# Two of four layer norms take their statistics on ScalarE, and the last two batches' second-attention tiles get new places and a second bank

### What does this kernel compute?

```python
# x: (16, 100, 256), ctx: (16, 361, 256); 16 heads of 16; every layernorm is (x - mean) / sqrt(var + 1e-5)
def xattn0(x, ctx):           # L0: top-32 attention
    Q, K, V = heads(x @ Wq.T + bq), heads(ctx @ Wk.T + bk), heads(ctx @ Wv.T + bv)
    s = Q @ K.T / 4
    top, idx = top_k(s, 32)                       # per head and query, of 361 keys
    return merge(softmax(top) @ V[idx]) @ Wo.T + bo
def moe(x):                   # L0: 8 experts, hidden 352, top 2 by sigmoid(x @ gate.T) + bias
    routed = sum of 2: (bf16) square(relu((x * score) @ w_up.T)) @ w_down.T
    return routed + square(relu(x @ shared_up.T)) @ shared_down.T
def xattn1(x, ctx):           # L1: full attention with rotary embedding on Q and K
    Q, K, V = rope(heads(x @ Wq1.T)), rope(heads(ctx @ Wk1.T)), heads(ctx @ Wv1.T)
    return merge(softmax(Q @ K.T / 4) @ V) @ Wo1.T
def ffn1(x):                  # L1: x and weight in blocks of 32, scaled and rounded to the FP6 e2m3 grid
    return dequant(mx_fp6(x)) @ dequant(mx_fp6(weight)).T + bias

x = x + xattn0(layernorm(x), ctx)      # norm 0
x = x + moe(layernorm(x))              # norm 1
x = x + xattn1(layernorm(x), ctx)      # norm 2
x = x + ffn1(layernorm(x))             # norm 3
```

### Which lines change?

For the first norm of steps 0 to 14 and the fourth norm of steps 3 to 15, ScalarE adds up each row in a Copy pass with an accumulated output, GpSimd turns the sum into the negated mean, ScalarE adds up the squares of row minus mean in a second pass, and GpSimd computes the factor and normalises. The transposes of the normed rows of the first norm move from tick 11 to 13, and its queries from tick 12 to 14. The tiles of batch 14 from the seventh on begin two or four ticks later, those of batch 15 two ticks later. For both batches every other tile is transposed into bank S0b instead of TB. The tail work of steps 17 and 18 stands four ticks later. In step 18 VectorE does the fourth norm's last pass and the scaling itself, and outside steps with a selection the rounding to the grid takes seven joined operations instead of ten.

```diff
+        LATER = {6: 2, 7: 4, 8: 4, 9: 4, 10: 4, 11: 4, 12: 4}
+        def begins(b, t):
+            if b == BATCH - 2:
+                later = LATER.get(t, 0)
+            else:
+                later = 2 if b == BATCH - 1 else 0
+            return TICKS * (b + 2) + SECOND + 2 * t + later
+        def on_act(st, n):
+            return FIRST_STEP < st.off < BATCH
+        def tail_shift(st):
+            return 4 if st.off > BATCH else 0
-            return S0[0] if alone(b) and t % 2 else S1
+            return S0[0] if alone(b) and alt(b, t) else S1
+        def turn_bank(use, b, t):
+            return S0[1] if use == "pt1" and alone(b) and alt(b, t) else TB
...
TensorE:
-            def transposes(st, use, src, n):
-                T.wait_free(pe, st, use)
+            def transposes(st, use, b, src, n):
+                ps = turn_bank(use[0], b, use[1])
+                if use[0] == "pt1" and alone(b) and (b.off, use[1]) != (BATCH - 2, 0):
+                    wait(pe, T.free, T.before(st, use) - 1)
+                else:
+                    T.wait_free(pe, st, use)
...
-                    wait(pe, e1_ready, b.n(NT, max(t - 1, 0)))
+                    wait(pe, e1_ready, b.n(NT, t - 1 if (b.off, t) != (BATCH - 2, 0) else 0))
...
-                    if k == 11:
+                    if k == 13:
                         pe.wait_ge(xn_ready[0], prep.n(1, 1))
                         transposed(B, PB, st, "xn0T", XN[0])
+                    if k == 11:
                         values(A, PA, st, "v0_1", "wv0", 1, ctxT).then_inc(A.full, 1)
-                    if k == 12:
+                    if k == 14:
                         queries0(st, prep)
...
ScalarE:
+            def row_sum(n, b, x):
+                nc.scalar.activation(XN[n][:, :], x, ACT.Copy, accum_out=rowsum[:, n:n + 1]).then_inc(sum_ready[place(n)], 1)
+            def row_squares(n, b, x, count):
+                act.wait_ge(mean_ready[place(n)], count)
+                nc.scalar.activation(XN[n][:, :], x, ACT.Square, bias=minus_mean[:, n:n + 1], accum_out=sqsum[:, n:n + 1]).then_inc(sq_ready[place(n)], 1)
...
+                if tail and on_act(st, 3):
+                    if k == 9:
+                        B.wait_read(act, st, "out1")
+                        row_sum(3, tail, X3[:, :])
+                    if k == 10:
+                        row_squares(3, tail, X3[:, :], tail.n(1, 1))
+                if prep and on_act(st, 0):
+                    if k == 9:
+                        act.wait_ge(x_loaded, prep.n(16, 16))
+                        row_sum(0, prep, X[prep.par][:, :])
+                    if k == 11:
+                        row_squares(0, prep, X[prep.par][:, :], prep.n(1))
...
VectorE (h is half a tick):
-                        layer_stats(X3[:, :], 3)
-                    if h == 19:
+                        if not on_act(st, 3):
+                            layer_stats(X3[:, :], 3)
+                    if h == 19 + d and not on_act(st, 3):
                         layer_mv(3)
+                    if h == 20 + d and st.off == LAST_STEP:
+                        dve.wait_ge(rstd_ready, 1)
+                        nc.vector.tensor_scalar(XN[3][:, :], X3[:, :], mv[:, 3, 0:1], rstd[:, 3:4], ALU.subtract, ALU.mult).then_inc(xn_ready[3], 1)
...
-                    if 36 <= h < 41 and not att0:
+                    if 40 <= h < 47 and not att0:
...
-                        on_grid(nc.vector, link, linked, marks, QW, TOK, DM, xd_ready, range(2 * (h - 36), 2 * (h - 35)))
+                        joined_grid(h - 40)
...
-                if prep:
+                if prep and not on_act(st, 0):
                     if h == 16:
...
                         layer_stats(X[prep.par][:, :], 0)
...
GpSimd:
+            def mean_of(n, count):
+                gp.wait_ge(sum_ready[place(n)], count)
+                nc.gpsimd.tensor_scalar(minus_mean[:, n:n + 1], rowsum[:, n:n + 1], -1.0 / DM, 1.0, ALU.mult, ALU.mult).then_inc(mean_ready[place(n)], 1)
+            def norm_of(x, n, count):
+                gp.wait_ge(mean_ready[place(n)], count)
+                gp.wait_ge(sq_ready[place(n)], count)
+                m = link(nc.gpsimd.tensor_scalar(rstd[:, n:n + 1], sqsum[:, n:n + 1], 1.0 / DM, 1e-5, ALU.mult, ALU.add))
+                linked(m)
+                m = link(nc.gpsimd.tensor_tensor(rstd[:, n:n + 1], rstd[:, n:n + 1], minus_half[0:TOK, :], ALU.pow))
+                linked(m)
+                nc.gpsimd.tensor_scalar(XN[n][:, :], x, minus_mean[:, n:n + 1], rstd[:, n:n + 1], ALU.add, ALU.mult).then_inc(xn_ready[n], 1)
...
+                    if k == 10 and tail and on_act(st, 3):
+                        mean_of(3, tail.n(1, 1))
+                    if k == 10 and prep and on_act(st, 0):
+                        mean_of(0, prep.n(1))
...
+                        if on_act(st, 3) and k == 11:
+                            norm_of(X3[:, :], 3, tail.n(1, 1))
...
+                        if on_act(st, 0) and k == 12:
+                            norm_of(X[prep.par][:, :], 0, prep.n(1))
-                        if k in (14, 23):
+                        if k in (15, 23):
```

More of the change, by code:

```diff
@@ L83, with step_has @@
 FIRST_STEP, LAST_STEP = -1, 18
+def step_has(off, lag):
+    return 0 <= off - lag < BATCH
 def wait(eng, sem, value):
@@ L95, in __init__, with uses @@
     def __init__(self, full, free, plan, first=()):
-        self.full, self.free, self.plan, self.first = full, free, plan, [(u, -1) for u in first]
+        self.full, self.free, self.plan = full, free, plan
+        self.first = [(u, -1) for u in first]
+    def uses(self, step):
+        if callable(self.plan):
+            return self.plan(step)
+        return self.first if step.off == FIRST_STEP and self.first else self.plan
     def before(self, step, use):
@@ L101, in before @@
         for j in range(FIRST_STEP, step.off):
-            n += sum(0 <= j - lag < BATCH for _, lag in self.plan)
-        for u, lag in (self.first if step.off == FIRST_STEP else self.plan):
+            n += sum(step_has(j, lag) for _, lag in (self.plan(Step(j)) if callable(self.plan) else self.plan))
+        for u, lag in self.uses(step):
             if u == use:
                 break
-            n += 0 <= step.off - lag < BATCH
+            n += step_has(step.off, lag)
         return n
@@ L154, in attention_ffn_kernel @@
         mv = sb("mv", [TOK, 4, 2])
+        rowsum, minus_mean, sqsum = (sb(n, [TOK, 4]) for n in ("rowsum", "minus_mean", "sqsum"))
         rstd = sb("rstd", [TOK, 4])
@@ L227, in attention_ffn_kernel @@
         ct0_ready, ct1_ready, c0_turned, c1_turned = sem("ct0_ready"), sem("ct1_ready"), sem("c0_turned"), sem("c1_turned")
+        sum_ready, mean_ready, sq_ready = ([sem(f"{x}_ready{n}") for n in (0, 3)] for x in ("sum", "mean", "sq"))
         mv_ready = [sem(f"mv_ready{n}") for n in range(4)]
         xn_ready = [sem(f"xn_ready{n}") for n in range(4)]
+        rstd_ready = sem("rstd_ready")
         x1_ready, xb_ready, x3b_ready = sem("x1_ready"), sem("xb_ready"), sem("x3b_ready")
@@ L243, in pt0_of, with second, s1_of, e1_of @@
             return (k // 2 - 2, 0) if k % 2 and k > 3 else None
[L245 to L259, removed]
+        LATER = {6: 2, 7: 4, 8: 4, 9: 4, 10: 4, 11: 4, 12: 4}
[5 more added lines that the diff above has]
+            return TICKS * (b + 2) + SECOND + 2 * t + later
+        TILE_AT = {begins(b, t): (t, b) for b in range(BATCH) for t in range(NT)}
+        def second(st, k, behind):
+            at = TILE_AT.get(TICKS * st.off + k - behind)
+            return (at[0], st.off - at[1]) if at else None
+        def s1_of(st, k):
+            return second(st, k, 0)
+        def e1_of(st, k):
+            return second(st, k, 1)
+        def pt1_of(st, k):
+            return second(st, k, 2)
+        def on_act(st, n):
+            return FIRST_STEP < st.off < BATCH
+        def place(n):
+            return n // 3
         def alone(b):
             return b.off + 2 >= BATCH
-        plan_a, plan_b, plan_t = [], [], []
-        plan_a += [("k1a", 1), ("v1_0", 1), ("v1_1", 1), ("cx1T", 3), ("k0a", -1), ("xn1T", 1), ("sh_up", 1), ("v0_1", -1), ("q0", -1),
-                   ("k0b", -1), ("xeT0", 1)]
+        plan_a, plan_b = [], []
+        plan_a += [("k1a", 1), ("v1_0", 1), ("v1_1", 1), ("cx1T", 3), ("k0a", -1), ("xn1T", 1), ("sh_up", 1), ("v0_1", -1),
+                   ("k0b", -1), ("q0", -1), ("xeT0", 1)]
         plan_a += [(f"up{x}", 1) for x in range(len(UPS))] + [("xn2T", 1), ("q1", 1)]
@@ L270, in attention_ffn_kernel, with plan_t @@
                    ("moe", 1), ("xqT", 3), ("ff", 3)]
[L271 to L275, removed]
+        def plan_t(step):
+            plan = []
+            for k in range(TICKS):
+                if pt0_of(k):
+                    plan.append((("pt0", pt0_of(k)[0]), pt0_of(k)[1]))
+                if pt1_of(step, k):
+                    t, lag = pt1_of(step, k)
```

(84 more changed lines are left out.)

39 lines of the change are left out of this document (21 added, 18 removed).

### Where does the old version spend its time?

How to read it: one execution, slowest core, us unless ns; L and a number is a source line. 1 busy time by engine, 2 the same in 40 slices (tenths; PEclk the granted TensorE clock), 3 DMA queues, 4 the chain that set the end, 5 groups by cost and what they waited for, 6 DMA issues and landing times.

```text
span 1109.6 us, 26041 instructions
## 1 busy us (share of the span) xinstructions
PE 959.2 (86%) x8388; PEld 657.1 (59%) x8388; DVE 992.7 (89%) x3205; ACT 742.5 (67%) x1659; POOL 749.7 (68%) x1138
## 2 busy tenths in 40 slices
PE   5678899989999989989999999989998999888783
PEld 3345565666666666666666666666666666555541
DVE  4998898999999999999999999999999999994343
ACT  2656577676867777686867767686867767674531
POOL 3836665776868777777868777776868777666311
PEclk9677899999999999999999999999999999999976
DMA  7330100001010100001010100001010100000000
GB/s 230 100 89 18 32 18 19 19 15 39 15 39 15 36 18 21 21 15 39 15 40 15 36 19 10 30 15 40 15 37 18 36 18 7 18 15 22 9 1 7
DMA packets 25983, 33.84 MB, mean 30 GB/s; under 512 B 3538, under 2 KB 23290, under 8 KB 25850
## 3 DMA queue, kind: packets, MB, share of 16 engines
q1 hardware_dynamic: 25146, 31.91, 9.5%
q10 hardware_dynamic: 704, 0.27, 0.1%
HBM read 22.98 MB, written 1.64 MB: 22 GB/s over the span
## 4 chain that ended last, share of the span: by engine, by line
PE 49%; DVE 26%; issue 10%; ACT 8%; POOL 5%; DMA 1%; ACTq 0%; DVEq 0%; POOLq 0%; another core or an unknown queue 0%; SPq 0%
PE PA L462 15%; DVE V L1203 11%; DVE R L1224 10%; PE PB L462 10%; PE S L462 7%; PE TB L509 6%; PE C L462 3%; PE S0a L462 3%; DVE nb L1133 2%; PE S0b L462 2%; POOL XN L1275 2%; POOL WT L1306 1%; ACT XET L815 1%; ACT E L1004 1%; ACT HR L815 1%
## 5 line engine op out<-in xcount | busy, mean ns | idle before, releaser
L1224 DVE MATCH_REPLACE8 R<-V,R 128x361 f32<-128x361 f32 (+1 forms) x624 | 318.0, 515 | 0.0
L1203 DVE MAX8 V<-R 128x8 f32<-128x361 f32 (+1 forms) x624 | 299.7, 516 | 2.9
L1306 POOL TENSOR_TENSOR WT<-E,ER 128x361 f32<-128x361 f32 (+1 forms) x208 | 198.8, 961 | 88.6 <-ACT ER L846 86.3
L815 ACT ACTIVATE PT<-TB 128x384 f32<-128x384 f32 (+1 forms) x416 | 198.7, 478 | 89.3 <-PE TB L509 88.2
L462 PE MATMUL S<-K,QB 128*128 128x361 f32 (+1 forms) x424 | 163.5, 473 | 3.6 <-POOL QB L1280 3.6
L1133 DVE TENSOR_REDUCE nb<-S 128x1 f32<-128x361 f32 (+1 forms) x196 | 100.9, 515 | 44.3 <-PE S L462 44.2
L509 PE MATMUL TB<-ident_sb,E 128*128 128x128 f32 (+1 forms) x624 | 105.8, 279 | 29.8 <-ACT E L1004 21.0
L509 PE MATMUL TB<-ident_sb,WT 128*128 128x128 f32 (+1 forms) x624 | 107.2, 282 | 22.1 <-POOL WT L1306 19.6
L846 ACT ACTIVATE ER<-R,nb 128x361 f32<-128x361 f32 (+1 forms) x208 | 123.0, 595 | 3.9 <-DVE R L1224 3.9
L1004 ACT ACTIVATE E<-S,nb 128x361 f32<-128x361 f32 (+1 forms) x196 | 109.8, 560 | 21.1 <-DVE nb L1133 20.1
L509 PEld LDWEIGHTS TB<-ident_sb,E 128*128 128x128 f32 (+1 forms) x624 | 69.4, 142 | 68.0 <-issue 32.4
(11 more groups left out here) (173 smaller groups left out, 2162.0 us busy)
## 6 DMA issues: line engine op xcount, KB each, us to landing
ctxT<-in_ctxT SPq DMA_DIRECT2D x32, 361.0 KB, 3.2
KS<-KP SPq DMA_DIRECT2D x32, 180.5 KB, 2.2
PT<-in_w_up SPq DMA_DIRECT2D x4, 704.0 KB, 5.9
PT<-in_w_down SPq DMA_DIRECT2D x8, 256.0 KB, 3.9
Xin<-in_x SPq DMA_DIRECT2D x16, 100.0 KB
QR<-QR SPq DMA_DIRECT2D x32, 50.0 KB, 1.8
out<-X SPq DMA_DIRECT2D x16, 100.0 KB
PT<-in_w_down SPq DMA_DIRECT2D x8, 96.0 KB, 4.0
```

The source lines that it names most:

```text
L815: last = nc.scalar.activation(dst, src, func if bias is None else ACT.Identity, **({} if bias is None else {"bias": bias}))
L1203: ins = nc.vector.max(out=V8[0:n, q, r, :], in_=src)
L1224: ins = nc.vector.match_replace(out=r_of(t)[0:n, :], in_to_replace=V8[0:n, q, r, :], in_values=src, imm_value=GONE)
L1306: nc.gpsimd.tensor_tensor(WT[q][0:n, 0:KEYS], E[ebuf(b, t)][0:n, :], ER[q][0:n, :], ALU.subtract).then_inc(w0_ready, 1)
```

### How fast was the old version?

| what | us |
|---|---|
| median of 3 runs | 1110.32 (1109.85 to 1113.06) |
| the profiled execution's own time | 1111.47 |
| its span | 1109.6 |
| busy: PE, DVE | 959.2 (86%), 992.7 (89%) |
| busy: ACT, POOL | 742.5 (67%), 749.7 (68%) |

### Did it help?

Change in run time: +1.6%.

The changed kernel took 1128.45 us (median of 4 runs, 1125.82 to 1131.4) against 1110.09 us before; the ratio is 1.0164 with a 95% interval of 1.0145 to 1.0182. The forecast was 1090 us.

A forecast was written before the change was run, and what follows sets the result against it. The prediction took VectorE to set the pace of the steady steps. From 1110.3 us it took 10 us for the steps, 8 us for the end and 2 us for the last step, giving 1090 us, range 1077 to 1104 us.

The forecast's parts named there:

- that VectorE sets the pace: In the steady steps VectorE is the limit, busy 59.96 us of a 62 us window against TensorE's 56.60 us.
- 60% of the 16.1 us: Steady steps: of 28 x 0.574 = 16.1 us of statistics taken off VectorE, about 10 us was estimated to come through.
- that ScalarE has room, though it waits in order for the mean: Steady steps: ScalarE, busy 45.09 of 62 us, can take four more 100x256 passes per step, though waiting for GpSimd's mean.
- the way to a slower kernel: Steady steps: ScalarE's waits and added passes delay TensorE, 15 steps grow some 1.5 us each, about 1123 us; slower 0.07.
- The end: about 10 us forecast: End of the kernel: 8 us from batch 14's tiles and the second bank, plus about 2 us in the last step.
- the last step: Last step: normalising and scaling move from GpSimd to VectorE, and the grid takes seven operations instead of ten; about 2 us.
- batch 14's moved tiles and the second bank: End: three tiles fill TensorE's gap, and a second bank for turned weights spares waits on copies out; together 8 us.
- a gap of about 6 us: End: TensorE's time before the last batch's scores at 1054.73 us, to be filled by batch 14's last three tiles.
- the clock was not kept up as hoped: End: filling the gap should also keep the clock up, where the stretch after it had a granted clock of 0.80.

### Why was the prediction wrong?

**The main cause.** With the sums and squares on ScalarE, GpSimd finishes the first norm of a batch (norm 0; the fourth is norm 3) too late for TensorE. ScalarE's pass over the squares stands in its queue behind the copy HS, which waits for TensorE: GpSimd had the means at 538.65 and 539.04 us, the passes that use them began at 541.16 and 542.02 us. So GpSimd idles 2.31 us, where before it finished norm 0 and began norm 3. Then it runs HS (0.69 us), KS (1.72 us), norm 3, a difference and norm 0 one after the other, and TensorE's weight loads wait some 2.1 us in each step for the last (15.0 us in 7 records). A step grew from 62.67 to 64.7 us, and the steps together by 27.8 us, while the end of the kernel gained 7.6 us. With all statistics back on VectorE, and the rest of the change kept, the kernel took 1107.32 instead of 1128.45 us. With norm 0's alone back it took 1105.51 us, so norm 3's move costs nothing. With only KS moved out of GpSimd's way it took 1115.75 us. With both norms put ahead of HS and KS, norm 0 came in time (18.8 us after the attention's division, where TensorE loads its rows 19.9 us after it), but the kernel took 1138.19 us, since then the differences came last (TensorE's matmuls waited 15.7 us for them in the stretch from 430 to 920 us). In both orders something that TensorE needs is late behind the wait.

**The step that failed first: that VectorE sets the pace, and that 60% of the 16.1 us taken off it, about 10 us, come through.** None that can be told did. VectorE was the busiest engine, 59.96 of 62 us, and leaving the 1.15 us of these statistics out of every step, with nothing in exchange, left the step at 62.9 us and the time at 1106.61 against 1107.32 us. The chain of waits changes engines within a step. It is on VectorE in two stretches of some 10 and 7 us, and on TensorE and ScalarE for the some 35 us in which the statistics stood. Most of what VectorE saved there it waited for again at the next scores of the second attention (16.1 instead of 11.9 us in 7.8 steps). The chain for a single step of the kernel before had this; the forecast took the busy share of a window for the pace. The Trainium skill, page Perfetto Trace Analysis, section Identifying the Most-Contended Engine, calls the engine with the highest occupancy the one to optimize first; here the runs decide otherwise for work in this part of the step.

**The second: that ScalarE has room, though it waits in order for the mean.** It had room: its copy HS came 14.62 us after the attention's division before and after the change, and with norm 3 on it the step was 62.99 us, against 62.93 us without. For the mean it waited once in the whole trace of the changed kernel, 1.7 us. The forecast priced ScalarE's delay of TensorE at 1.5 us a step as the way to a slower kernel, about 1123 us, with a chance of 7%. That this comes near the 2.0 us a step and the 1128.45 us measured is luck: the delay was in GpSimd's queue, which needs the squares, and had the norms early in the step before. The forecast put nothing at GpSimd's side and didn't ask where in its queue the norms now stood, which the diff shows: norm 0's tick 9 became tick 12, behind a wait and 1.72 us of KS, for rows needed at tick 13.

**The end: about 10 us forecast.** From the last HS to the end it gained 7.6 us in the changed kernel and 9.3 us in the kernel with the end's changes alone. Of the forecast's parts, the last step gave 2.55 us against about 2, which leaves 5.1 us in the changed kernel where 8 were forecast for batch 14's moved tiles and the second bank; no run parts these two. The forecast read the time before the last batch's scores as a gap of about 6 us, but TensorE was already busy in it for 1.56 of 6.40 us, and its one long wait was 3.58 us, now 1.65. The stretch of low clock went from 14.3 us at a mean granted clock of 0.56 to 9.5 us at 0.64; the clock was not kept up as hoped. And the end's changes alone made the kernel no faster that can be told (1108.35 us, ratio 0.9974 to 1.0005). Its steps took 8.2 us more in the trace, some 2 of them because most steps were 0.25 to 0.3 us longer, and 5.6 in three steps at a mean granted clock of 0.97. Which of the small shifts in the steps makes them longer, and why the clock fell in these three, stays open.

### What carries over to other kernels?

Before work is taken off the busiest engine, follow the chain of waits through one period and see on which engine it is at that spot: an engine that is 97% busy may still have the removed work at a spot where another engine is last. Before work is handed to an engine with room, look at both queues it touches: the producer's, for what it waits on ahead of the new work, and above all the consumer's, which may lose the free time in which it did the follow-up.

### What did the runs show of the hardware?

The normalising pass on GpSimd over 100x256 numbers took 1238 ns as (x - mean) * factor and 554 ns as (x + minus_mean) * factor. The groups of the changed kernel:

```profile
L1403 POOL TENSOR_SCALAR XN<-X,mv,rstd 100x256 f32<-100x256 f32 x34 | 42.1, 1238 | 3.9
...
L1391 POOL TENSOR_SCALAR XN<-X,minus_mean,rstd 100x256 f32<-100x256 f32 x13 | 7.2, 554 | 1.4
```

The Trainium skill, page Perfetto Trace Analysis, section GPSIMD Engine Instruction, advises to take such times from the spacing of starts. That agrees here: 0.52 us from the pass at 544.73 us to the next instruction at 545.25 us, and 1.31 us from a pass at 534.22 us to one at 535.53 us in the same kernel. The two forms differ in the operation and in where the first scalar lies; which of them matters wasn't tried. A pass of ScalarE with an accumulated output is followed by a second record, ACTIVATION_READ_ACCUMULATOR, of 0.19 to 0.22 us; two such pairs in a row start 0.40 us apart (537.84 and 538.24 us), so here the read overlapped the next pass in the records.
